# Row tiles and column tiles for the tail channels of an audio tower's projections

## The edit

The projection computes its three banks in another order: first the three products that need all 128 rows and columns (each stream's main block, and both tails' own), then the two products of a tail into a main bank, each with 64 of the array's rows, then the two of a main block into the tail bank, each with 64 of its columns. The zero padding of the weights is no longer multiplied in these four. The output products do the main products of two banks first, then the four tail products, each with 64 rows, alternating between the streams. So that the streams alternate, the banks are in another order and hold other groups of rows, and the mel products wait for the third addition instead of the second.

```diff
-            O_BANKS = (6, 7, 3, 5)
+            O_BANKS = (6, 3, 7, 5)
+            O_GROUPS = ((0, 1), (4, 5), (2, 3), (6, 7))
...
                     def project(w, src, banks):
 
-                        mms = []
-                        for n, b in enumerate(banks):
-                            parts = ((0, n), (1 + n, 2)) if n < 2 else ((3, 0), (4, 1), (5, 2))
-                            for k, (piece, blk) in enumerate(parts):
-                                mm = pe.matmul(ps[:, b, 0:FRAMES], w4_s[:, w, piece, :], src[:, blk, :],
-                                               start=(k == 0), stop=(k == len(parts) - 1))
-                            mms.append(mm)
+                        first, second, tail = (ps[:, b, 0:FRAMES] for b in banks)
+                        pe.matmul(first, w4_s[:, w, 0, :], src[:, 0, :], start=True, stop=False)
+                        pe.matmul(second, w4_s[:, w, 0, :], src[:, 1, :], start=True, stop=False)
+                        pe.matmul(tail, w4_s[:, w, 5, :], src[:, 2, :], start=True, stop=False)
+                        mms = [pe.matmul(first, w4_s[0:CB, w, 1, :], src[0:CB, 2, :], start=False, stop=True),
+                               pe.matmul(second, w4_s[CB:128, w, 2, :], src[CB:128, 2, :], start=False, stop=True)]
+                        pe.matmul(tail[0:CB, :], w4_s[:, w, 3, 0:CB], src[:, 0, :], start=False, stop=True)
+                        mms.append(pe.matmul(tail[CB:128, :], w4_s[:, w, 4, CB:128], src[:, 1, :], start=False, stop=True))
                         return mms
...
-                            for n, b in enumerate(O_BANKS):
-                                for g in (2 * n, 2 * n + 1):
-                                    s, c = divmod(g, TILES)
-                                    dst, cols = ps[0:ROWS, b, (g % 2) * C:(g % 2 + 1) * C], slice(c * ROWS, (c + 1) * ROWS)
-                                    pe.matmul(dst, z[:, s, cols], wo_s[:, 0, :], start=True, stop=False)
-                                    mm = pe.matmul(dst, z[:, 2, cols], wo_s[:, 1 + s, :], start=False, stop=True)
-                                mm.then_inc(ao_pe.sem, 1)
+                            for n in (0, 2):
+                                for m in (n, n + 1):
+                                    for g in O_GROUPS[m]:
+                                        s, c = divmod(g, TILES)
+                                        pe.matmul(ps[0:ROWS, O_BANKS[m], (g % 2) * C:(g % 2 + 1) * C], z[:, s, c * ROWS:(c + 1) * ROWS],
+                                                  wo_s[:, 0, :], start=(g % 2 == 0), stop=False)
+                                mms = []
+                                for g in range(2):
+                                    for m in (n, n + 1):
+                                        s, c = divmod(O_GROUPS[m][g], TILES)
+                                        half = slice(s * CB, (s + 1) * CB)
+                                        mms.append(pe.matmul(ps[0:ROWS, O_BANKS[m], g * C:(g + 1) * C], z[half, 2, c * ROWS:(c + 1) * ROWS],
+                                                             wo_s[half, 1 + s, :], start=False, stop=(g == 1)))
+                                for mm in mms[2:]:
+                                    mm.then_inc(ao_pe.sem, 1)
...
-                                after(pe, att_vec, "h1", o)
+                                after(pe, att_vec, "h2", o)
...
                         for n, b in enumerate(O_BANKS):
                             after(dve, ao_pe, f"o{n}", p)
-                            dve.tensor_tensor(hslot(p, 2 * n, 2), ps[0:ROWS, b, 0:2 * C].rearrange("q (g c) -> q g c", g=2),
-                                              hslot(p, 2 * n, 2), ALU.add).then_inc(att_vec.sem, 1)
+                            rows = hslot(p, O_GROUPS[n][0], 2)
+                            dve.tensor_tensor(rows, ps[0:ROWS, b, 0:2 * C].rearrange("q (g c) -> q g c", g=2), rows,
+                                              ALU.add).then_inc(att_vec.sem, 1)
```

## The program it belongs to

```python
# attention, C = 192 channels
k = jnp.einsum('btc,oc->bto', xk, Wk)
v = jnp.einsum('btc,oc->bto', xv, Wv)
r = jnp.einsum('btc,oc->bto', xr, Wr)
y = _wkv(time_decay, time_first, k, v)
h = h + jnp.einsum('btc,oc->bto', jax.nn.sigmoid(r) * y, Wo)
# the router's hidden layer
hid = jax.nn.relu(jnp.einsum('bsd,hd->bsh', x, Wr1) + br1)
```

## Baseline

| | before |
|---|---|
| time, median of 3 runs | 1234.5 us |
| the profiled execution: its own time / its span | 1244.51 us / 1242.7 us |
| TensorE (PE) busy, whole span | 1038.2 us, 84% |
| VectorE (DVE) / ScalarE (ACT) / GpSimd (POOL) busy | 713.5 / 642.1 / 486.0 us |
| stretch 50 to 550 us: PE / DVE / ACT / POOL busy | 393.31 / 369.86 / 326.78 / 199.19 us |
| stretch 50 to 550 us: granted PE clock, share of full | 0.81 |

### One profiled run, no edit

The page is one execution under the profiler, slowest core; times in us unless marked ns, Lnnn a source line. Parts: engine busy times, 40 slices in busy tenths (PEclk is TensorE's granted clock), DMA queues, the critical chain, the costliest instruction groups (busy, mean ns, idle before and its releaser), DMA issues.

```text
span 1242.7 us, 23239 instructions
## 1 busy us (share of the span) xinstructions
PE 1038.2 (84%) x5564; PEld 857.4 (69%) x5565; DVE 713.5 (57%) x1748; ACT 642.1 (52%) x1301; POOL 486.0 (39%) x412
## 2 busy tenths in 40 slices
PE   4776888989898977544099999999999999999996
PEld 2333555545454545332099999999999999999995
DVE  1256968687878787775444444444444444444443
ACT  2377585767676765644144444444444444444442
POOL 0001025454535463857623333333333333333333
PEclk9988878787878788666599999999999999999999
DMA  3000102020202024352213232322323233223232
GB/s 100 13 13 1 38 1 69 21 70 20 71 19 71 18 60 169 125 198 77 52 27 46 42 45 42 45 42 42 45 43 44 41 45 44 43 41 44 42 45 30
DMA packets 73122, 63.47 MB, mean 51 GB/s; under 512 B 24747, under 2 KB 68727, under 8 KB 72439
## 3 DMA queue, kind: packets, MB, share of 16 engines
q0 software_dynamic: 31296, 25.68, 14.3%
q1 hardware_dynamic: 41783, 37.27, 10.2%
HBM read 30.15 MB, written 32.57 MB: 50 GB/s over the span
## 4 chain that ended last, share of the span: by engine, by line
PE 56%; DVE 13%; issue 12%; ACT 9%; POOL 6%; DMA 2%; SPq 1%; POOLq 0%; DVEq 0%; ACTq 0%
PE ps L582 19%; PE ps L606 12%; PE ps L592 7%; PE ps L609 7%; POOL slots L846 5%; PE ps L430 5%; ACT mixed_cols L663 2%; ACT rows_s L663 2%; DMA slots<-rows_s,posu 2%; DVE wkv_cols L936 2%; DVE late_cols L988 2%; PE ps L566 2%; DVE st L903 1%; PE ps L610 1%; DVE late_cols L983 1%
## 5 line engine op out<-in xcount | busy, mean ns | idle before, releaser
L883 POOL DMA_INDIRECT out_rows<-yb,ids x132 | 206.1, 1561 | 387.8 <-DMA out_rows<-yb,ids 256.6
L846 POOL DMA_INDIRECT slots<-rows_s,posu x128 | 203.2, 1587 | 140.2 <-issue 140.2
L823 ACT ACTIVATE midt_hi<-ps 128x384 fp32r<-128x384 f32 x264 | 115.3, 489 | 233.3 <-PE ps L592 233.1
L1229 DVE SCALAR_TENSOR_TENSOR yb<-ps,xb,y_lo 128x192 f32<-128x192 f32 x132 | 55.2, 418 | 308.5 <-ACT y_lo L811 274.6
L606 PE MATMUL ps<-w_s,midt_hi 128*128 x792 | 196.0, 355 | 1.5 <-DVE yb L1229 1.5
L430 PE MATMUL ps<-mixed_cols,late_cols 128*128 128x500 f32 x336 | 165.0, 647 | 18.6 <-DVE mixed_cols L928 17.3
L430 PEld LDWEIGHTS ps<-mixed_cols,late_cols 128*128 128x128 f32 x336 | 69.6, 214 | 105.4 <-issue 100.5
L1244 DVE TENSOR_TENSOR midt_lo<-ps,midt_hi 128x384 fp32r<-128x384 f32 x264 | 133.6, 547 | 0.3 <-ACT midt_hi L823 0.3
L606 PEld LDWEIGHTS ps<-w_s,midt_hi 128*128 128x128 f32 x792 | 125.5, 189 | 4.9 <-issue 2.6
L609 PEld LDWEIGHTS ps<-w_s,midt_lo 128*128 128x128 f32 x792 | 125.5, 189 | 0.0
L609 PE MATMUL ps<-w_s,midt_lo 128*128 x792 | 125.4, 267 | 0.0
(11 more groups left out here) (177 smaller groups left out, 2029.4 us busy)
## 6 DMA issues: line engine op xcount, KB each, us to landing
xb<-slots SPq DMA_DIRECT2D x132, 98.0 KB
out_rows<-late_cols SPq DMA_DIRECT2D x8, 750.0 KB
w_s<-in_w SPq DMA_DIRECT2D x4, 1152.0 KB, 9.5
late_cols<-in_x SPq DMA_DIRECT2D x9, 390.6 KB
w1b_hl<-in_w1b SPq DMA_DIRECT2D x4, 768.0 KB, 7.3
w1a_lo<-in_w1a SPq DMA_DIRECT2D x4, 768.0 KB, 12.3
out_rows<-yb,ids POOLq DMA_INDIRECT x132, 3.5
slots<-rows_s,posu POOLq DMA_INDIRECT x128, 4.4
```

The lines of the kernel that those rows point to most:

```text
L823: act.activation(midt_hi[:, half * FC // 2:(half + 1) * FC // 2, :], ps[:, MT[half], 0:F // 2].rearrange("p (c m) -> p c m", m=128), ACT.C ...
L846: pool.indirect_dma_start(out=slots, out_offset=bass.IndirectOffsetOnAxis(posu[:, k, g:g + 1], 0), in_=xrow[:, k, g, :], in_offset=None, b ...
L883: pool.indirect_dma_start(out=out, out_offset=bass.IndirectOffsetOnAxis(ids[j % 2][:, 0:1], 0), in_=yb[j % 2][:, :], in_offset=None, bound ...
```

## Measured

The kernel now needs 1.2% less time.

The changed kernel takes 1221.43 us (median of four runs, 1218.25 to 1224.19) against 1236.41 us before (four runs, 1234.05 to 1239.78): 15.0 us less, ratio 0.9876, 95% interval 0.9835 to 0.9917.

The account below looks back on a forecast made before the run. The first stage was taken as bound by a loop through VectorE, ScalarE and TensorE, not one engine. Saving 1.2 us a turn in value and key projections, times seven turns, gave 8 us: 1226 us, range 1207 to 1243.

Parts of the forecast that it names:

- The faster output products are worth nothing: First stage: 32 record times become 24 to 26, but TensorE only waits longer for VectorE's mix; worth nothing.
- The receptance and router projections gain nothing, since ScalarE is the limit in the second half of a turn: Second half of a turn: ScalarE is itself the limit, so these two projections gain nothing.
- A pair overlaps wholly or in part, so value and key save 3.5 or 1.7 us a turn, less 0.6 us for changes of shape; taken as 1.2 us: Value and key projections: 14 record times each become 10 or 12, saving 3.5 or 1.7 us; 1.2 us a turn expected.
- the upper case of 2.9 us: Value and key projections: full overlap's 3.5 us a turn, less 0.6 us for changes of tile shape.
- The 0.6 us: Value and key projections: estimated loss of some 0.6 us a turn for changes of tile shape.
- Seven like turns: First stage: the expected 1.2 us a turn was multiplied by seven turns, giving 8 us.
- VectorE's own work sets a floor of 2 to 3 us: First-stage chain: VectorE's own work allows the row normalization perhaps 2 to 3 us earlier.
- The low clock may come more often and turn the sign: First stage: TensorE gets the low clock more often, records take up to twice 0.43 us; about 1245 us, slower 0.20.
- The router's first hidden block, finished later in its projection, may hold ScalarE: Router projection: its first hidden block comes later and holds ScalarE; with the low clock, about 1245 us.
- the side forecast: Whole kernel: faster; chance of faster by over 0.5% was 0.52.
- the likeliest case: Whole kernel: 1.2 us a turn times seven turns, 8 us less, 1226 us.

## Looking back

### Why the prediction was right, and where a term was off

The main cause: the value and key projections lie on the loop through VectorE, TensorE and ScalarE that sets the length of a turn (one step of the pipeline of stream pairs), and their four tail products, tiled on half of the array's rows or columns each, now run two at a time. With the tiles in these two projections alone the kernel took 1222.0 us beside 1238.6 us, ratio 0.9894 (0.9857 to 0.9930); the whole change measured 1221.4 us against 1236.4 us. With the new order but no tiles it took 1238.8 us beside 1238.6 us.

Point by point, each step of the prediction in a few words first:

- *The faster output products are worth nothing.* Right within the noise: with these alone tiled the kernel took 1238.1 us beside 1238.6 us, ratio 1.0003 (0.9978 to 1.0028). TensorE waited for VectorE's mix, the input of the value projection, for 21.1 us in all instead of 17.3 us.
- *The receptance and router projections gain nothing, since ScalarE is the limit in the second half of a turn.* Nothing gained is right within what the runs tell apart: with all four projections tiled the kernel took 1222.5 us, with value and key alone 1222.0 us. That ScalarE is the reason was not tested.
- *A pair overlaps wholly or in part, so value and key save 3.5 or 1.7 us a turn, less 0.6 us for changes of shape; taken as 1.2 us.* This is the term that was mis-sized. The overlap is whole: the records of a pair, two for each product, start within 0.01 us of each other. A key projection at full clock took 4.72 us in place of 6.08 us, so value and key together save some 2.7 us (2 x 1.36) a turn, near the upper case of 2.9 us. The 0.6 us stood on no row; in the trace after, the four steps of the paired records took 0.35 us a projection more than four whole records, 0.7 us for the two. The Trainium skill, "TensorE: Matmul & The Clock Gate", Part 3 on packing small matmuls, says that products on different tiles run concurrently, with starts some 4 ns apart. This trace agrees on the starts (0 to 0.01 us).
- *Seven like turns.* Off as well: the turns are not alike, and there are eight. In the traces, where the first stage is 20.7 us shorter, the three turns in which the pipeline fills gained 10.5 us (4.5, 2.8 and 3.2 us), the five behind them 8.0 us (0.1 to 3.3 us each), the end of the stage 2.3 us. The first turn holds some luck of the clock: with the projections alone tiled it gained 2.8 us and not 4.5 us, since there the granted clock was 0.66 of full around its value projection (40 to 45 us). ScalarE's longest wait for the key projection before, 5.3 us, is the first turn's as well; in the five later turns it is 1.8 us each.
- *VectorE's own work sets a floor of 2 to 3 us.* Borne out in kind: in the five later turns the key projection now waits for its own mix, and TensorE waits for mixes 12 times instead of 7. No run changed VectorE's work, so the size of the floor isn't shown.
- *The low clock may come more often and turn the sign.* Between 100 and 500 us the granted clock was 0.82 of full before and 0.77 after, and the sign did not turn. On the two projections that count the low clock cost no more than before; it moved. In each of the five later turns one of the two was slowed: before always the value's (7.55 to 7.80 us, where it took 6.04 us at full clock in the second turn), after it three times the value's (6.11 to 6.48 us in place of 4.61 us) and twice the key's (6.39 and 6.40 us in place of 4.72 us). In the two turns with the slow key projection ScalarE waited 3.30 and 3.67 us for it and the turn gained 0.1 and 1.0 us; in the other three it waited 0.73 to 1.84 us and the turn gained 1.3 to 3.3 us.
- *The router's first hidden block, finished later in its projection, may hold ScalarE.* Between 30 and 560 us ScalarE waited for the router's blocks 7.3 us in all, three times, instead of 2.2 us; but with value and key alone tiled, and the router's products in their old order, it waited 8.0 us in six times. So the new order is not what shows there, and it did not turn the sign either.

The time lay in the range of 1207 to 1243 us, and on the side forecast. The gain was nearly twice the size of the likeliest case; the range, 36 us wide, is more than twice the gain, and that width took the miss in.

### What to carry to other kernels

Where a matrix is padded with zeros to the size of the array, look for products that use disjoint rows or disjoint columns, and issue them next to each other: here two took about 1.0 us in place of 1.7 us. Ask first which products lie on the loop: of four projections and the output products, two projections carried the whole gain as far as the runs tell it apart, and the time saved in the output products went in good part into TensorE's waits. Count the turns by kind: here the three turns in which the pipeline fills gained all that the two projections save (2.8 to 4.5 us each), the five behind them, where TensorE then waited for VectorE's mixes, 0.1 to 3.3 us.
